# Weight scales from sums of squares taken in phase A, weight halves made among the routing's tiles

### What is the reference?

```python
def reference(x, w_qkv, w_proj, temperature, router_w, w1, w2, w3):   # shortened
    x = x + attention(ln_c(x), w_qkv, w_proj, temperature)   # 8 heads, l2-normed q and k, softmax
    t = x.reshape(1, 256, 4096).transpose(0, 2, 1)           # 4096 tokens of 256
    flat = ln_t(t)[0]
    probs = softmax(flat @ router_w.T)                       # 8 experts
    top_p, top_i = top_k(probs, 2)
    gates = scatter(top_p / (sum(top_p) + 1e-9), top_i)
    h = silu(flat @ w1[e].T) * (flat @ w3[e].T)              # for each expert e, 682 wide
    y = h @ w2[e].T
    t = t + sum_e gates[:, e] * y_e
    return t.transpose(0, 2, 1).reshape(1, 256, 64, 64)
```

### What was edited?

In phase A GpSimd loads all expert weights in 26 units through three buffers, and ScalarE squares each unit and accumulates its row sums into `squares`, three or four units a chunk. The chunk loop is written out instead of looped over. At the start of phase B one matmul sums `squares` over the partitions, and VectorE makes all scales from the sums in a chain of 16 small operations. In `route` the largest magnitudes, the squares and the scale chain are gone; the first eight of the 16 w1 and w3 blocks get their high parts among ScalarE's tile copies and their low parts among VectorE's normalised rows, and the other eight, with the 16 w2 blocks, stay in the later loop.

```diff
+NU = 3 * E + 2
...
+        units = [w_v[:, e] for e in range(E) for w_v in (w1.rearrange("(k p) e h -> p e k h", p=P), w3.rearrange("(k p) e h -> p e k h", p=P))]
+        units += [w2[e, 0:(HC - 1) * P, :].rearrange("(k p) c -> p k c", p=P) for e in range(E)]
+        units += [w2[e:e + E // 2, (HC - 1) * P:H, :].rearrange("e p c -> p e c") for e in (0, E // 2)]
+        squares = sb("squares", [P, NU], F32)
+        scales = sb("scales", [P, 5], F32)
...
 phase_a:
+        NB = 3
+        wst = sb("wst", [P, NB, CK * H], F32, c)
...
+        def unit(u):
+            rows = HL if u >= 3 * E else P
+            return wst[0:rows, u % NB, 0:units[u].shape[1] * units[u].shape[2]]
...
             chunk(0, 0, first=True)
-            with eng.Fori(1, NW - 1, 2) as n:
-                chunk(n, 1)
-                chunk(n + 1, 0)
+            for n in range(1, NW - 1):
+                chunk(n, n % 2)
...
 gpsimd, behind the memset of K8:
+                for u in range(NU):
+                    if u >= NB:
+                        g.wait_ge(u_sq, u - NB + 1)
+                    g.dma_start(unit(u).rearrange("p (a b) -> p a b", a=units[u].shape[1]), units[u]).then_inc(u_in[u % NB], 16)
...
 scalar:
+                def square_unit(u):
+                    if u == 3 * E:
+                        s.wait_ge(sq_clear, 1)
+                    s.wait_ge(u_in[u % NB], 16 * (u // NB + 1))
+                    at = unit(u)
+                    s.activation(at, at, ACT.Square, accum_out=squares[0:at.shape[0], u:u + 1]).then_inc(u_sq, 1)
...
 scalar, chunk, behind the copies of V:
+                    mine = range(NU * n // NW, NU * (n + 1) // NW)
+                    square_unit(mine[0])
                     if not last:
                         stds(n + 1)
+                    for u in mine[1:]:
+                        square_unit(u)
...
 phase_b, tensor, ahead of the first step:
+                pe.matmul(ps[:, bank(1), 0:NU], ones[:], squares[:], start=True, stop=True).then_inc(sq_ps, 1)
 phase_b, vector, ahead of the first step:
+                def scale_weights():
+                    summed = ps[:, bank(1), 0:NU]
+                    v.wait_ge(sq_ps, 1)
+                    chain(v.tensor_reduce(tot[:, 0:1], summed[:, 0:2 * E], X, ALU.add))
+                    chain(v.tensor_reduce(tot[:, 1:2], summed[:, 2 * E:NU], X, ALU.add))
+                    chain(v.tensor_reduce(tot[:, 2:3], summed[:, 0:2 * E], X, ALU.max))
...
+                    chain(v.tensor_tensor(scales[:, 4:5], scales[:, 4:5], tot[:, 2:3], ALU.mult))
...
 route, vector, in the loop over tiles:
                     v.tensor_scalar(XH[:, t % XR], X1[:, t], best[:, t], rs[:, t], ALU.subtract, ALU.mult).then_inc(xn, 1)
-                def size(m):
-                    v.wait_ge(wx_in[m], 16)
-                    v.tensor_reduce(big[:, m], WX[:, m + AHEAD].rearrange("p k h -> p (k h)"), X, ALU.max, apply_absolute_value=True).then_inc(sized, 1)
-                for m in range(2 * E):
-                    size(m)
...
+                    if t > XR and t % 2:
+                        w_lo((t - XR) // 2)
...
 route, vector, the loop with the one-hot rows:
-                v.wait_ge(aggr, 8)
+                v.wait_ge(aggr, 5)
                 for t in range(NT):
-                    if t % 2 == 0:
-                        w_lo(t // 2)
-                    else:
+                    if t % 4 == 0:
+                        w_lo(E + t // 4)
+                    if t % 2:
                         w2_lo(t // 2)
...
 route, scalar, in the loop over tiles:
-                for e in range(E):
-                    s.wait_ge(w2_in[e], 32)
-                    if e:
-                        s.wait_ge(squared2, e)
-                    s.activation(squares, W2X[:, 2 * e + 1:2 * e + 3].rearrange("p m k c -> p (m k c)"), ACT.Square, accum_out=big2[:, e]).then_inc(squared2, 1)
+                    if t >= XR - 4 and t % 2 == 0 and (t - XR + 4) // 2 < E:
+                        w_hi((t - XR + 4) // 2)
...
 route, scalar, behind the exponential:
+                for m in range(E, 2 * E):
+                    w_hi(m)
+                    w2_hi(2 * (m - E))
+                    w2_hi(2 * (m - E) + 1)
```

More of the change, by code:

```diff
@@ L72, in build, with phase_a @@
             q_first = sem("q_first", ab)
[L73 to L78, removed]
+            phase_a(nc, ab, sb, sem, ps, x_v, wqkv, wproj, temp, rw, ident, ones, sel, rwt, wpt, K8, V, QS, shh, Q8, q_first, units, squares)
+            phase_b(nc, sb, sem, ps, x_v, ident, ones, sel, wpt, K8, V, QS, late, Q8, q_dram, x1_v, st, mv, q_first, squares, scales)
+        phase_c(nc, sb, sem, ps, ident, rwt, x1_v, mv, scales, w1, w2, w3, normed, expert_out, out_v)
+def phase_a(nc, ab, sb, sem, ps, x_v, wqkv, wproj, temp, rw, ident, ones, sel, rwt, wpt, K8, V, QS, shh, Q8, q_first, units, squares):
     with ExitStack() as c:
@@ L104, in phase_a @@
         epsc = sb("epsc", [P, 1], F32, c)
+        NB = 3
+        wst = sb("wst", [P, NB, CK * H], F32, c)
+        u_in = [sem(f"u_in{b}", c) for b in range(NB)]
+        u_sq, sq_clear = sem("u_sq", c), sem("sq_clear", c)
+        def unit(u):
+            rows = HL if u >= 3 * E else P
+            return wst[0:rows, u % NB, 0:units[u].shape[1] * units[u].shape[2]]
         x_in, w_in, const_ready, shift_ready, scale_ready = [sem(n, c) for n in ("x_in", "w_in", "const_ready", "shift_ready", "scale_ready")]
@@ L127, in load_x @@
                 def load_x(at):
-                    sp.dma_start(xin[:], x_v[:, :, bass.ds(at, W)]).then_inc(x_in, 16)
+                    sp.dma_start(xin[:], x_v[:, :, at:at + W]).then_inc(x_in, 16)
                 def lay(at):
@@ L132, in lay @@
                         for j in range(HALF):
-                            sp.dma_start(K8[r * D:(r + 1) * D, j:NH:HALF, bass.ds(at, W)],
+                            sp.dma_start(K8[r * D:(r + 1) * D, j:NH:HALF, at:at + W],
                                          kl[j * D:(j + 1) * D, a, :, :]).then_inc(laid, 16)
@@ L144, in _ @@
                 load_x(2 * W)
[L145 to L151, removed]
+                for n in range(1, NW - 2):
+                    sp.wait_ge(split_ready, OC * n)
+                    lay((n - 1) * W)
+                    sp.wait_ge(centred, CK * (n + 2))
+                    load_x((n + 2) * W)
                 for m in range(NW - 3, NW):
@@ L158, in _ @@
             def _(g):
+                g.memset(squares[:, 3 * E:NU], 0.0).then_inc(sq_clear, 1)
                 g.memset(ident[:], 0.0).then_inc(const_ready, 1)
@@ L206, in finish @@
                             src = qraw[:, o].rearrange("p (c n r) -> p n r c", n=NW, r=RW)
-                            hi, lo = [QS[:, :, part, o, :].rearrange("p n (r c) -> p n r c", r=RW)[:, :, :, bass.ds(n * (W // R), W // R)]
+                            hi, lo = [QS[:, :, part, o, :].rearrange("p n (r c) -> p n r c", r=RW)[:, :, :, n * (W // R):(n + 1) * (W // R)]
                                       for part in (HI, LO)]
@@ L291, in chunk @@
                             s.wait_ge(v_ps, 2 * n + t // 2 + 1)
-                        s.activation(V[:, bass.ds(n * TW + t, 1), :], ps[:, QK + t // 2, (t % 2) * C:(t % 2 + 1) * C].rearrange("p (a c) -> p a c", a=1),
+                        s.activation(V[:, n * TW + t:n * TW + t + 1, :], ps[:, QK + t // 2, (t % 2) * C:(t % 2 + 1) * C].rearrange("p (a c) -> p a c", a=1),
                                      ACT.Copy, scale=rt[:, b, t:t + 1]).then_inc(v_ready, 1)
+                    mine = range(NU * n // NW, NU * (n + 1) // NW)
+                    square_unit(mine[0])
                     if not last:
                         stds(n + 1)
+                    for u in mine[1:]:
+                        square_unit(u)
                 s.wait_ge(const_ready, CONSTS)
@@ L365, in _, with phase_b @@
                 spread(NW - 1)
-def phase_b(nc, sb, sem, ps, x_v, ident, ones, sel, wpt, K8, V, QS, late, Q8, q_dram, x1_v, st, mv, q_first):
+def phase_b(nc, sb, sem, ps, x_v, ident, ones, sel, wpt, K8, V, QS, late, Q8, q_dram, x1_v, st, mv, q_first, squares, scales):
     HALFS = 2 * NW
@@ L413, in phase_b @@
         q_in = [sem(f"q_in{f}", c) for f in range(2)]
-        aggr = sem("aggr", c)
+        aggr, sq_ps, sc = sem("aggr", c), sem("sq_ps", c), sem("sc", c)
+        tot = sb("tot", [P, 3], F32, c)
+        half_e = sb("half_e", [P, 4], F32, c)
         dumped = [sem(f"dumped{i}", c) for i in range(3)]
@@ L508, in values @@
                     n, f = divmod(hf, 2)
+                    if t == 0 and hf == 1:
+                        pe.wait_ge(sc, 3)
                     if t == 0 and n:
@@ L644, in _, with chain @@
             def _(v):
+                def scale_weights():
+                    n_sc = [0]
+                    def chain(ins):
+                        n_sc[0] += 1
+                        ins.then_inc(sc, 1)
+                        v.wait_ge(sc, n_sc[0])
+                    summed = ps[:, bank(1), 0:NU]
```

(86 more changed lines are left out.)

### What does the profiler show before the change?

How to read it: one execution, slowest core, us unless ns; L and a number is a source line. 1 busy time by engine, 2 the same in 40 slices (tenths; PEclk the granted TensorE clock), 3 DMA queues, 4 the chain that set the end, 5 groups by cost and what they waited for, 6 DMA issues and landing times. The chain is left out here.

```text
span 1926.5 us, 44033 instructions
## 1 busy us (share of the span) xinstructions
PE 1728.4 (90%) x17393; PEld 867.7 (45%) x17394; DVE 1463.1 (76%) x1565; ACT 1245.6 (65%) x1588; POOL 271.0 (14%) x298
## 2 busy tenths in 40 slices
PE   6896899999999999999999999642579999999995
PEld 3453233433433334333343343541456677667762
DVE  6666699899899998998999989467944554554556
ACT  2443799999999999999999999233522222222221
POOL 6000110001001000110101001000023323223220
PEclk9999899999999999999999999655579999999995
DMA  1221665565565656555556556490001111111117
GB/s 55 55 70 45 187 140 120 131 142 133 127 135 122 149 127 136 129 130 138 121 130 149 132 116 141 157 376 10 0 28 38 44 38 40 42 38 41 41 35 267
DMA packets 78717, 204.85 MB, mean 106 GB/s; under 512 B 10624, under 2 KB 48720, under 8 KB 64112
## 3 DMA queue, kind: packets, MB, share of 16 engines
q0 software_dynamic: 23232, 135.55, 30.9%
q1 hardware_dynamic: 55344, 67.26, 11.0%
HBM read 53.74 MB, written 25.56 MB: 41 GB/s over the span
## 5 line engine op out<-in xcount | busy, mean ns | idle before, releaser
L631 ACT ACTIVATE Pb<-ps 128x1024 f32<-128x1024 f32 x732 | 704.8, 1193 | 25.9 <-PE ps L502 23.5
L681 DVE TENSOR_TENSOR sums<-sums,Pb 128x2048 f32<-128x2048 f32 x276 | 632.5, 2292 | 50.7 <-ACT Pb L631 26.2
L502 PE MATMUL ps<-Q,K 98*32 98x512 f16 x8192 | 574.2, 382 | 25.6 <-PEq L124 17.6
L502 PEld LDWEIGHTS ps<-Q,K 98*32 98x32 f16 x8192 | 187.3, 95 | 517.0 <-issue 230.8
L516 PE MATMUL ps<-Pb,V 128*32 128x512 f32 x2928 | 379.3, 594 | 0.0
L631 ACT ACTIVATE late<-ps 128x1024 f32<-128x1024 f32 x292 | 292.2, 1195 | 11.0 <-PE ps L502 9.3
L1107 PE MATMUL ps<-WX,xt 128*128 x1704 | 272.7, 309 | 9.8 <-issue 7.6
L1162 ACT ACTIVATE hT<-ps 128x512 f16<-128x512 f32 (+1 forms) x142 | 61.9, 487 | 339.5 <-PE ps L1114 339.5
L681 DVE TENSOR_TENSOR sums<-sums,late 128x2048 f32<-128x2048 f32 x108 | 247.5, 2292 | 20.6 <-ACT late L631 11.0
L1190 DVE TENSOR_TENSOR hT<-ps,hT 128x512 f16<-128x512 f32 (+1 forms) x142 | 72.6, 553 | 191.5 <-ACT hT L1162 191.5
L1107 PEld LDWEIGHTS ps<-WX,xt 128*128 128x128 f16 x1704 | 147.3, 97 | 130.8 <-issue 29.9
(11 more groups left out here) (218 smaller groups left out, 1439.9 us busy)
## 6 DMA issues: line engine op xcount, KB each, us to landing
dsums<-Pb POOLq DMA_DIRECT2D x67, 1024.0 KB, 7.3
dsums<-late POOLq DMA_DIRECT2D x29, 1024.0 KB, 7.4
sums<-dsums POOLq DMA_DIRECT2D x15, 1024.0 KB, 7.5
WX<-in_w SPq DMA_DIRECT2D x16, 682.0 KB, 12.2
Y<-expert_out SPq DMA_DIRECT2D x16, 512.0 KB, 8.8
K<-kl SPq DMA_DIRECT2D x96, 64.0 KB, 2.0
Q<-q_dram SPq DMA_DIRECT2D x168, 32.0 KB, 1.9
W2X<-in_w SPq DMA_DIRECT2D x8, 640.0 KB
```

Source lines behind the costliest of these rows:

```text
L502: m = pe.matmul(ps[r * D:(r + 1) * D, score_banks(h) + b], K8[0:KR, f * HALF + j, t * P + r * D:t * P + (r + 1) * D], Q8[0:KR, f, j, :], s ...
L631: s.activation(Pb[i % NP][:, 2 * a:2 * a + 2], ps[:, at:at + 2], ACT.Exp).then_inc(expd, 1)
L681: v.tensor_tensor(sums[:, hf % 2], sums[:, hf % 2], Pb[i % NP], ALU.add).then_inc(v_sum, 1)
```

### What were the times without the change?

| | |
|---|---|
| median of three runs | 1929.62 us |
| the profiled execution's own time | 1928.38 us |
| its span | 1926.5 us |
| TensorE matmul busy | 1728.4 us (90%) |
| VectorE busy | 1463.1 us (76%) |
| ScalarE busy | 1245.6 us (65%) |
| GpSimd busy | 271.0 us (14%) |
| phase A in the timeline | 0 to about 200 us |
| `route` in the timeline | 1232.6 to about 1404 us |

### What was predicted before the run?

The prediction took VectorE to set the end in `route` and the later loop; 23 us from the earlier start plus 12.5 us from the later loop minus 3 us in phase A gave 32.5 us less, 1897 us, between 1890 and 1907.

### Faster or slower?

The edit saved 1.7% of the run time.

The changed kernel took 1897.59 us (median of 4 runs, 1895.22 to 1898.42) against 1929.78 us for the kernel before (4 runs): a ratio of 0.9826, 95% interval 0.9811 to 0.9840. The profiled execution took 1897.12 us, its span is 1895.3 us, 31.2 us under the span before.

The account below looks back on a forecast made before the run.

Parts of the forecast that it names:

- The earlier start: In `route`: with scales known since phase B, routing starts once the last logits are there, about 23 us gained.
- May stretch the tile loop by 2 to 4 us: In `route`: eight low parts among the tiles load three engines nearly alike and may lengthen the tile loop 2 to 4 us.
- The later loop: In `route`: the eight low parts leave this loop, which VectorE sets, saving 8 x 1.56 = 12.5 us.
- Late loads and the two chunks with four units may cost 1 to 4 us: Phase A: most of 39 us of squares hides in ScalarE's waits; the remainder costs 1 to 4 us, 3 in the sum.
- The scale chain absorbed by phase B: Start of phase B: the scale chain, about 3 us, is absorbed by VectorE's slack there.
- The other side: Phase A: weight loads late in every chunk cost 5 us a chunk or more, about 1935 us; slower had chance 0.03.

### Why the prediction came out right in its sum, and where it was wrong

**Main cause.** The routing waited for scales that it does not need. With the scales made in phase B, VectorE reads the logits 53.9 us after the start of `route` instead of 76.9. With eight low parts made among the tiles, the later loop with the one-hot rows is 12.4 us shorter, 57.7 us instead of 70.1. Together that is 35.4 us of VectorE's path; the median fell by 32.2 us, 1929.78 to 1897.59 us. In the kernel before VectorE waited here for the last w2 square, ahead of the scale chain and the logits:

```profile
1293.40 0.17 DVE L841 TENSOR_REDUCE bound<-big 128x1 f32<-128x16 f32 x1
1305.00 0.16 DVE L843 TENSOR_REDUCE bound<-big 128x1 f32<-128x8 f32 x1 [11.43 <-ACT WX L1003]
```

**The earlier start, forecast at 23 us: 23.0 us, right in size and partly by luck.** The forecast took it from the gap between the last tile copy and the read of the logits, in which VectorE finished the magnitudes, waited for the last w2 square and ran the scale chain. The runs confirm that both paths had to go for the whole gain. Without the magnitudes alone the kernel before kept its time (1931.37 us, ratio 0.9996): VectorE's wait for the squares grew from 11.43 to 34.12 us. Without the w2 squares alone it took 1919.85 us, and the logits came 10.5 us sooner. With the scales from phase A but all weight halves back in the later loop it took 1907.3 us, and the logits came 23.2 us sooner. The luck lies in the 3 us that the forecast took off for a longer tile loop.

**"May stretch the tile loop by 2 to 4 us": wrong.** From the first normalised row of the second half to the end of its last tile copy the loop took 19.17 us before (1264.08 to 1283.25) and 19.17 us after (1267.54 to 1286.71). With all halves put back into the later loop the logits came at 53.7 us instead of 53.9. The three engines were not loaded nearly alike: TensorE set this loop, busy for 18.70 of the 19.17 us before and 18.71 after, at a granted clock of 0.50 both times. The halves fitted beside it: without them VectorE was busy for 5.3 us only, and the loop still took 19.17 us. What took about as much off the 26.3 us between last copy and logits are two other things: the logits are read 1.98 us behind the last copy, since TensorE still has to finish its product, and the second half began 1.34 us later in `route`, behind a store of the first half. The latter was 32.6 to 32.9 us into `route` in three kernels of the old routing too (31.4 us in the profile before), so it is a spread of the executions rather than the change.

**The later loop, forecast at 8 x 1.56 = 12.5 us: held, 12.4 us.** With the halves put back it took 70.1 us again, though the median of those runs is only 9.7 us over the changed kernel's; what makes up the rest is not shown. VectorE sets that loop alone, busy for 55.6 of its 57.7 us: ScalarE's high parts and TensorE's products follow it.

**"Late loads and the two chunks with four units may cost 1 to 4 us", 3 us in the sum: not where the forecast put it, and in size open.** The squares themselves were sized well, 38.8 us busy against 39 forecast. In the steady chunks they hide wholly: the chunks follow each other at 19.61 us with the squares, at 19.61 us in the changed kernel without them, and at 19.61 us in the kernel before with only its loop written out. The chunk of the first four units shows how little is missing; ScalarE waits 0.57 us for the fourth load and goes straight on to the next chunk's copy, and the next standard deviation comes 19.63 us after the last:

```profile
108.05 0.69 ACT L289 ACTIVATE std<-ps,epsc 128x512 f32<-128x512 f32 x1 [1.24 <-PE ps L351]
...
112.11 1.34 ACT L297 ACTIVATE wst<-wst 128x1364 f32<-128x1364 f32 x1 [0.57 <-DMA wst<-in_w]
113.35 0.19 ACT L297 ACTIVATION_READ_ACCUMULATOR wst<-wst 128x1 f32 x1
113.53 0.60 ACT L304 ACTIVATE qraw<-ps 128x512 f32<-128x512 f32 x1
...
127.68 0.69 ACT L289 ACTIVATE std<-ps,epsc 128x512 f32<-128x512 f32 x1 [1.24 <-PE ps L351]
```

The times do not settle the term: without the loads and the squares the changed kernel took 1893.45 us, 4.1 us less, and its span in the trace is 1.6 us shorter. The trace has the gain in chunk 1 and the one after it, 2.2 us by the start of phase B, where TensorE's granted clock differed too (0.94 against 0.50 from 45 to 50 us).

**In the profiled executions the sum came out because other things cost what the steady chunks did not.** There 4.1 us of the 35.4 were given back, 2.1 us before `route` and 2.0 us behind the experts' first fetch, and neither stood in the prediction. The 2.1 us are 3.4 us lost in chunk 1, counted from 0, to TensorE's half clock, 0.5 us more in the chunk after it, 2.1 us won by the written-out loop in the five chunks that follow, and 0.3 us in phase B. The half clock does not need the change: of the four profiled kernels with the old phase A, one of them with its loop written out, two had a lower clock in chunk 1, and in one of these phase B began at 204.81 us, later than the changed kernel's 202.76. All three with the new phase A had it, the one without loads and squares included; whether the change makes it likelier is not shown. So one term of the sum, the stretch, had a wrong reason, one, the squares, does not show in the steady chunks, and two costs were missing. That the sum met the median within 1 us is luck in part.

**The scale chain absorbed by phase B: held.** Its 16 operations run from 206.15 to 209.28 us, and phase B takes 1032.0 us, 1031.5 and 1034.8 us in the two other kernels with the chain, against 1030.9 to 1032.6 us in the four without it. The 2.8 us of the longest are not explained.

**The other side, loads late in every chunk: did not come.** Two waits for a load, 2.0 us in all, in the 26 squares.

### What carries over to other kernels?

Before shortening a piece of work ahead of a join, ask what else arrives there: taking 23.8 us of VectorE work away gave nothing, because a second path, a load and its squares, ended 11.4 us later still; removing that path alone brought the logits 10.5 us forward, removing both 23.0 us. Values that depend on the weights alone can be made wherever an engine has waits of known length, and a unit of 1.5 us placed into a wait of 2.5 us cost nothing in the steady chunks here. Work that alternates with a bound engine's own rows is best moved to a loop that another engine bounds: the same eight rows cost 12.4 us in one loop and 0.2 us in the other.

### What did the runs show that was not expected?

**A faster first chunk went with a slower second one.** The windows view (stretch in us, its length, then busy us and count of PE, PEld, DVE, ACT, POOL, then the granted clock, the DMA share and GB/s) of the kernel before:

```profile
40.00:45.00 5.00, 4.65 (x25) 3.19 (x23) 3.83 (x2) 2.65 (x7) 0.00 (x0) 1.00 0.34 105
45.00:50.00 5.00, 4.73 (x16) 1.75 (x16) 3.77 (x8) 0.76 (x2) 0.00 (x0) 1.00 0.00 0
```

of the changed kernel:

```profile
40.00:45.00 5.00, 3.73 (x6) 1.69 (x6) 3.81 (x2) 3.91 (x8) 0.72 (x1) 0.50 0.57 201
45.00:50.00 5.00, 5.00 (x25) 3.65 (x23) 0.42 (x2) 1.73 (x3) 0.00 (x0) 0.50 0.41 140
```

and of the kernel before without the magnitudes, whose phase A is that of the kernel before:

```profile
40.00:45.00 5.00, 3.75 (x6) 1.71 (x6) 3.83 (x2) 2.56 (x6) 0.00 (x0) 0.50 0.29 105
45.00:50.00 5.00, 5.00 (x25) 3.63 (x23) 0.40 (x2) 0.84 (x2) 0.00 (x0) 0.50 0.01 3
```

In the last two TensorE ran the first chunk's products faster (16 of them in 7.11 us, against 9.74 us before), then stood idle for about 4 us until 41.3 us, because the second chunk waits for VectorE's centred input in all three. After that idle time its granted clock was 0.50, the lower of its two levels (1.2 GHz), and the next variance took 3.75 + 3.41 us instead of 1.96 + 1.84 us. The Trainium skill, "TensorE: Matmul & The Clock Gate", part 1 on the clock gate, warns that the number of products at the lower clock differs from run to run of the same kernel; the two executions of the old phase A agree, with 9.74 us in one and 7.11 us in the other for the same 16 products. The seven traces of this study go the same way: in the five in which the first chunk's 16 products took 7.11 us, TensorE then idled 3.8 to 5.1 us, its clock fell, and chunk 1's standard deviation came at 46.53 to 48.27 us; in the two in which they took 9.74 and 10.17 us, it came at 44.92 and 44.91 us. In the slower of these two the granted clock was 0.50 from 20 to 30 us; the kernel before is recorded at 1.00 there. No run sets the clock, so the cause is read from these seven and not tested.

**The written-out loop gives and takes.** It shortens the pitch by 0.42 us a chunk. The Trainium skill, "Runtime: NRT & Kernel Launch", section "Instruction fetch mechanics", says that a taken branch can force a fetch of instructions before execution goes on, one reason why kernels prefer to be unrolled; the shorter pitch fits that, though no run here shows the fetch itself. At the other end, in all four kernels with the written-out loop, SyncE's issue of the 16 loads of `Y` took 20.95 to 21.04 us instead of 19.33 to 19.59 us in the three with the loop, and VectorE's first wait for them was 13.2 to 13.3 us instead of 11.3 to 11.5 us. With only the loop written out, VectorE and SyncE there:

```profile
1893.74 0.48 DVE L1249 SCALAR_TENSOR_TENSOR fin<-Y,gate,X 128x256 f32<-128x256 f32 x1 [13.19 <-DMA Y<-expert_out]
...
1886.40 20.95 SPq L1235 DMA_DIRECT2D Y<-expert_out  x16
```

In the kernel before:

```profile
1892.49 0.48 DVE L1252 SCALAR_TENSOR_TENSOR fin<-Y,gate,X 128x256 f32<-128x256 f32 x1 [11.38 <-DMA Y<-expert_out]
...
1886.97 19.51 SPq L1238 DMA_DIRECT2D Y<-expert_out  x16
```

In the changed kernel this wait is 13.25 us, 1.9 of the 2.0 us by which its stretch behind the first fetch is longer. It goes with the loop in seven kernels of seven; by what it comes was not tried.
